# Corner additions merged, node-block sums woven into the softmax, block numbers read ahead of waits

**Profiler page.** The page is one execution under the profiler, slowest core; times in us unless marked ns, Lnnn a source line. Parts: engine busy times, 40 slices in busy tenths (PEclk is TensorE's granted clock), DMA queues, the critical chain, the costliest instruction groups (busy, mean ns, idle before and its releaser), DMA issues. The chain is left out here.

```text
span 9765.0 us, 138424 instructions
## 1 busy us (share of the span) xinstructions
PE 5661.7 (58%) x33282; PEld 4589.8 (47%) x33411; DVE 6427.1 (66%) x16744; ACT 3322.8 (34%) x7350; POOL 5680.0 (58%) x5785
## 2 busy tenths in 40 slices
PE   4333265555777775777774666666555555763333
PEld 3111154444655553666664666666434444433333
DVE  7555577774422222898897888888567777666666
ACT  0000043332144451222224777777442222332221
POOL 2777577773077772766663555555147766037776
PEclk8655556565577875666665555555565555875555
DMA  7332222223577772333346999999332223898887
GB/s 214 135 135 82 69 75 77 75 76 95 177 272 274 268 274 58 93 90 90 90 87 231 351 355 350 354 351 356 116 115 53 51 50 50 288 324 262 262 262 223
DMA packets 894562, 1760.01 MB, mean 180 GB/s; under 512 B 486979, under 2 KB 487288, under 8 KB 889897
## 3 DMA queue, kind: packets, MB, share of 16 engines
q0 software_dynamic: 317952, 1023.05, 33.1%
q1 hardware_dynamic: 537384, 598.27, 18.4%
q10 hardware_dynamic: 39168, 138.04, 3.6%
HBM read 1150.36 MB, written 611.50 MB: 180 GB/s over the span
## 5 line engine op out<-in xcount | busy, mean ns | idle before, releaser
L1706 POOL DMA_INDIRECT got<-corners,now x1664 | 1689.8, 1016 | 1518.1 <-DVE now L1696 645.1
L1706 POOL DMA_INDIRECT got<-node_rows,now x1664 | 1613.4, 970 | 1052.6 <-DVE now L1691 509.2
L1706 POOL DMA_INDIRECT got<-patches,now x832 | 796.3, 957 | 608.0 <-DVE now L1696 358.3
L2477 PE MATMUL sum_p<-msg_s,hot_s 128*128 128x64 f32 x3328 | 734.2, 422 | 508.3 <-DVE msg_s L1952 508.3
L902 POOL DMA_INDIRECT d_rows<-row x832 | 825.5, 992 | 302.0 <-issue 243.5
L2477 PEld LDWEIGHTS sum_p<-msg_s,hot_s 128*128 128x128 f32 x3328 | 717.7, 332 | 514.2 <-issue 514.2
L659 POOL DMA_INDIRECT s_rows<-row_now,pos_i x784 | 754.0, 962 | 272.4 <-issue 205.8
L2033 PE MATMUL acc_p<-msg,hot_s 128*128 128x32 f32 x1664 | 376.3, 402 | 683.4 <-DVE msg L1960 683.4
L1749 DVE TENSOR_TENSOR a<-a,sum_p 128x64 f32 x832 | 183.9, 221 | 776.3 <-issue 406.2
L2033 PEld LDWEIGHTS acc_p<-msg,hot_s 128*128 128x128 f32 x1664 | 362.8, 330 | 697.6 <-issue 697.6
L1646 ACT COPY z<-made_p 128x384 f32<-128x384 f32 x1225 | 499.3, 505 | 541.2 <-PE made_p L1622 459.7
(11 more groups left out here) (424 smaller groups left out, 13460.6 us busy)
## 6 DMA issues: line engine op xcount, KB each, us to landing
corners<-z SPq DMA_DIRECT2D x245, 960.0 KB
corners<-z SPq DMA_DIRECT2D x98, 864.0 KB
d_rows<-empty ACTq DMA_DIRECT2D x32, 1586.0 KB
row<-d_rows SPq DMA_DIRECT2D x104, 488.0 KB
corners<-z SPq DMA_DIRECT2D x49, 672.0 KB
s_rows<-empty ACTq DMA_DIRECT2D x32, 962.0 KB
row<-s_rows SPq DMA_DIRECT2D x104, 296.0 KB
got<-node_rows,now POOLq DMA_INDIRECT x1664
```

What stands on the lines that cost most here:

```text
L1706: pool.indirect_dma_start(out=to[b][:, t, :], out_offset=None, in_=table, in_offset=bass.IndirectOffsetOnAxis(ap=indices.now[b][:, t:t + 1 ...
L2477: m = nc.tensor.matmul(sum_p[b2][:, t, :], hot_s[b2][:, t, :], msg_s[b2][:, n, t, :], start=n == 0, stop=n == 1)
```

**Old kernel.**

- time, median of 3 runs (lowest to highest): 9763.52 us (9756.72 to 9765.53)
- the profiled execution: its time, its span: 9766.86 us, 9765.0 us
- VectorE (DVE) busy: 6427.1 us, 66%
- TensorE (PE) busy: 5661.7 us, 58%
- GpSimd (POOL) busy: 5680.0 us, 58%
- ScalarE (ACT) busy: 3322.8 us, 34%
- message phase, 5900 to 6000 us: DVE, ACT busy: 83.47 us, 72.49 us

**Task.**

```python
# attention: one message per edge, two heads of 32 features
alpha = ee / jnp.maximum(denom[dst], 1e-09)
msg = jax.nn.softmax(en * r_feat * alpha, axis=-1)
g_agg = jax.ops.segment_sum(msg, dst, num_segments=n)
g_sum = jnp.sum(g_agg, axis=1)
...
# spline convolution: 8 weighted corners per edge, summed by node
gathered = z[col[:, None] * K + idx]
msg = jnp.einsum('es,eso->eo', basis, gathered)
out = jax.ops.segment_sum(msg, row, num_segments=N)
```

**Patch.**

`Corners.halves` adds the corner pairs in two instructions of 1024 elements per partition instead of four of 512, and the last pair sum in one instead of two. In the message phase the 8 block additions and the softmax of a group become one function: additions 0 to 3 stand between the softmax's steps, 4 to 7 behind it, and each wait names the instruction that it needs. In six phases (turn, second sum, tent, spline, score, message) the register load and the copies of the block numbers are placed ahead of the waits that precede their use; in the tent phase the copies then serve both uses.

```diff
+    def step(self, ins):
+        ins.then_inc(self.sem, 1)
+        self.n += 1
+        return self.n
+
+    def until(self, n):
+        self.eng.wait_ge(self.sem, n)
...
+def blocks_of(k, eng):
+    return [block_of(k, eng, t) for t in range(T)]
...
@@ turn phase (DVE); the second sum phase alike
+                        load_blocks(k, dve, k.of_src, g - 1)
+                        now = blocks_of(k, dve)
                         dve.wait_ge(summed, g + 1)
-                        load_blocks(k, dve, k.of_src, g - 1)
                         for t in range(T):
-                            to = at_block(sums, block_of(k, dve, t))
+                            to = at_block(sums, now[t])
...
@@ tent phase (PE); turn, spline, score and message phases alike
                         load_blocks(k, pe, k.of_src, g)
+                        now = blocks_of(k, pe)
                         pe.wait_ge(copied, g + 1)
                         for t in range(T):
-                            m = nc.tensor.matmul(here_p[:, t, 0:D_IN], turned_s[:, t, :], at_block(t16, block_of(k, pe, t)),
+                            m = nc.tensor.matmul(here_p[:, t, 0:D_IN], turned_s[:, t, :], at_block(t16, now[t]),
...
-                            m = nc.tensor.matmul(at_block(acc, block_of(k, pe, t)), hot_s[b2][:, t, :], msg[b2][:, t, :],
+                            m = nc.tensor.matmul(at_block(acc, now[t]), hot_s[b2][:, t, :], msg[b2][:, t, :],
...
@@ Corners
+    def beside(self, g, a, d):
+        C, span = self.C, Convolution.SPAN
+        return window(g[:], (a * 15 + d) * C, [(span * C, T), (3 * C, 2), (1, C)])
+
+    def facing(self, g, b):
+        C, span = self.C, Convolution.SPAN
+        return window(g[:], b * 3 * C, [(15 * C, 2), (span * C, T), (1, C)])
...
-        for n in range(4):
-            to = corner(at, n // 2, n % 2, 0, 1)
-            m = dve.tensor_tensor(to, to, corner(at, n // 2, n % 2, 1, 1), ALU.add)
+        for a in range(2):
+            to = self.beside(at, a, 0)
+            m = dve.tensor_tensor(to, to, self.beside(at, a, 1), ALU.add)
         c.after(m)
-        for a in range(2):
-            m = dve.tensor_tensor(msg[:, a].unsqueeze(2), corner(at, a, 0, 0, 1), corner(at, a, 1, 0, 1), ALU.add)
-        return m
+        return dve.tensor_tensor(msg[:], self.facing(at, 0), self.facing(at, 1), ALU.add)
...
@@ message phase (DVE)
-                def softmax(g, b):
-
+                def sums_and_softmax(g, b):
+
+                    ex, b2 = prod[b % 4], b % 2
+                    load_blocks(k, dve, k.of_src, g)
+                    now = blocks_of(k, dve)
+
+                    def add(t):
+                        to = at_block(shift, now[t])
+                        return c.step(dve.tensor_tensor(to, to, sum_p[b2][:, t, :], ALU.add))
+
+                    dve.wait_ge(summed_s, g + 2)
+                    added = add(0)
                     dve.wait_ge(exped, g + 2)
-                    ex, b2 = prod[b % 4], b % 2
-                    c.after(dve.tensor_reduce(total[:], per_head(ex), AX.X, ALU.add))
-                    c.after(dve.reciprocal(total[:], total[:]))
-                    c.after(dve.tensor_tensor(per_head(ex), per_head(ex), last(total[:], D_IN), ALU.mult))
+                    made = c.step(dve.tensor_reduce(total[:], per_head(ex), AX.X, ALU.add))
+                    c.until(added)
+                    added = add(1)
+                    c.until(made)
+                    made = c.step(dve.reciprocal(total[:], total[:]))
+                    c.until(added)
+                    added = add(2)
+                    c.until(made)
+                    made = c.step(dve.tensor_tensor(per_head(ex), per_head(ex), last(total[:], D_IN), ALU.mult))
+                    c.until(added)
+                    added = add(3)
+                    c.until(made)
                     dve.tensor_tensor(msg_d[b2][:], ex[:, :, 0:D_IN], ex[:, :, D_IN:], ALU.add).then_inc(based_d, 1)
-
-                def add_sums(g, b2):
-                    dve.wait_ge(summed_s, g + 2)
-                    load_blocks(k, dve, k.of_src, g)
-                    for t in range(T):
-                        to = at_block(shift, block_of(k, dve, t))
-                        c.after(dve.tensor_tensor(to, to, sum_p[b2][:, t, :], ALU.add))
+                    for t in range(4, T):
+                        c.until(added)
+                        added = add(t)
+                    c.until(added)
...
-                        add_sums(g - 1, 1 - b2)
-                        softmax(g - 1, b + 3)
+                        sums_and_softmax(g - 1, b + 3)
```

More of the change, by code:

```diff
@@ L867, in _ @@
                         for t in range(T):
-                            m = nc.tensor.matmul(feat_p[:, t, :], turned_s[:, t, :], at_block(h16, block_of(k, pe, t)), start=True, stop=True)
+                            m = nc.tensor.matmul(feat_p[:, t, :], turned_s[:, t, :], at_block(h16, now[t]), start=True, stop=True)
                         m.then_inc(picked, 1)
@@ L1743, in group_of @@
                     one_hot(dve, hot_d[b2][:], column16[:], k.lo_d[:, tiles(g)]).then_inc(hot, 1)
+                    load_blocks(k, dve, k.of_dst, g - 1)
+                    now = blocks_of(k, dve)
                     dve.wait_ge(summed, g + 1)
-                    load_blocks(k, dve, k.of_dst, g - 1)
                     for t in range(T):
-                        to = at_block(dest, block_of(k, dve, t))
+                        to = at_block(dest, now[t])
                         c.after(dve.tensor_tensor(to, to, sum_p[1 - b2][:, t, :], ALU.add))
@@ L2211, in base @@
                 load_blocks(k, pe, k.of_dst, g)
+                now = blocks_of(k, pe)
                 pe.wait_ge(copied, g * 2 + 2)
                 for t in range(T):
-                    to = feat[:, bass.ds(block_of(k, pe, t), 1), D_HID:].rearrange("p a f -> p (a f)")
+                    to = feat[:, bass.ds(now[t], 1), D_HID:].rearrange("p a f -> p (a f)")
                     m = nc.tensor.matmul(dst_p[:, t, :], turned_s[:, t, :], to,
@@ L2456, in sums @@
                     for t in range(T):
-                        m = nc.tensor.matmul(at_block(acc, block_of(k, pe, t)), hot_d[b2][:, t, :], msg_d[b2][:, t, :],
+                        m = nc.tensor.matmul(at_block(acc, now[t]), hot_d[b2][:, t, :], msg_d[b2][:, t, :],
                                              start=False, stop=False)
@@ L2485, in _ @@
                 c = Chain(dve, own)
-                def softmax(g, b):
-                    dve.wait_ge(exped, g + 2)
-                    ex, b2 = prod[b % 4], b % 2
-                    c.after(dve.tensor_reduce(total[:], per_head(ex), AX.X, ALU.add))
-                    c.after(dve.reciprocal(total[:], total[:]))
-                    c.after(dve.tensor_tensor(per_head(ex), per_head(ex), last(total[:], D_IN), ALU.mult))
-                    dve.tensor_tensor(msg_d[b2][:], ex[:, :, 0:D_IN], ex[:, :, D_IN:], ALU.add).then_inc(based_d, 1)
-                def add_sums(g, b2):
-                    dve.wait_ge(summed_s, g + 2)
-                    load_blocks(k, dve, k.of_src, g)
-                    for t in range(T):
-                        to = at_block(shift, block_of(k, dve, t))
-                        c.after(dve.tensor_tensor(to, to, sum_p[b2][:, t, :], ALU.add))
+                def sums_and_softmax(g, b):
+                    ex, b2 = prod[b % 4], b % 2
+                    load_blocks(k, dve, k.of_src, g)
+                    now = blocks_of(k, dve)
+                    def add(t):
[3 more added lines that the diff above has]
+                    added = add(0)
+                    dve.wait_ge(exped, g + 2)
+                    made = c.step(dve.tensor_reduce(total[:], per_head(ex), AX.X, ALU.add))
[10 more added lines that the diff above has]
+                    c.until(made)
+                    dve.tensor_tensor(msg_d[b2][:], ex[:, :, 0:D_IN], ex[:, :, D_IN:], ALU.add).then_inc(based_d, 1)
+                    for t in range(4, T):
+                        c.until(added)
+                        added = add(t)
+                    c.until(added)
                 cells(dve, c, 0)
@@ L2533, in _ @@
                         dve.scalar_tensor_tensor(below[b2][:], alpha[b2][:], -1.0, flat(a.most), ALU.mult, ALU.mult).then_inc(weighed, 1)
-                        add_sums(g - 1, 1 - b2)
-                        softmax(g - 1, b + 3)
-                add_sums(G - 1, (G - 1) % 2)
-                softmax(G - 1, G - 1)
+                        sums_and_softmax(g - 1, b + 3)
+                sums_and_softmax(G - 1, G - 1)
                 dve.wait_ge(summed_d, G + 3)
```

**Estimate beforehand.** The prediction took VectorE's order to pace the message phase, with a second loop through the softmax and exponentials limiting the gain. Sum: 9763.5 - 55 (message phase) - 10 (tent phase), about 9700 us, between 9640 and 9756 us.

**Outcome.** Run time stayed within half a per cent, down by 0.47%.

| | before | after |
|---|---|---|
| time, median (lowest to highest), us | 9762.99 (9756.72 to 9770.88), 8 runs | 9719.42 (9704.37 to 9725.75), 8 runs |
| ratio to before, 95% interval | | 0.9953 (0.9942 to 0.9964) |
| the profiled execution's span, us | 9765.0 | 9714.8 |
| mean period of the message phase, us per group | 16.35 | 15.90 |

A forecast was written before the change was run, and what follows sets the result against it.

The forecast's parts named there:

- VectorE paces the message phase, and saves about 0.9 us per group: Message phase: VectorE's order sets the pace, one softmax per 15.9 us; its own path shortens by some 0.9 us per group.
- the forecast was 0.25: Message phase: merged corner additions, with the last pair sum, were estimated to save 0.25 us per group.
- eight gaps between block additions: Message phase, VectorE: 112 us idle between additions; four of eight gaps fall under softmax steps, about 0.6 us per group.
- A second loop, from softmax over attention sums, one-hot matrix and exponentials back to softmax, limits what comes through: Message phase: this loop takes 14.65 of the 15.9 us, so not all of VectorE's saving comes through.
- That loop grows to about 15.3 us, because three additions now lie inside it: Message phase: three additions of 0.22 us before the softmax's result lengthen the second loop from 14.65 to about 15.3 us.
- An ordinary group gains 0.5 us, one in four gains 0.9: Message phase: ordinary groups gain near 0.5 us; only those with more VectorE work, one in four, gain the full 0.9.
- it was put at 55 us: Message phase: the forecast's total saving, 55 us over 104 groups.
- The transfers may take a little back: Message phase: transfers at a share of 0.93, leaving about 7%, may take back a little of the gain.
- A slower kernel, if each woven addition keeps its register work of 0.15 us exposed: Message phase: the second loop would grow to about 16.0 us, the time to 9785 us; slower had chance 0.07.
- The tent phase saves 10 us: Tent phase: VectorE waited 112.8 us for TensorE's picked rows; earlier block numbers might save 10 us.
- Turn, second sum and spline phases keep their time: Turn, second sum and spline phases: paced by GpSimd's gathers and scatters, which do not change, so no gain.

**Why the gain was real but smaller than VectorE's saving.**

The main cause: in the message phase VectorE set the pace before, and its own path became about 1.0 us per group shorter. Of these 104 us, 47 us stayed as time (the period fell from 16.35 to 15.90 us over 104 groups) and 57 us went into waits of the softmax for ScalarE's exponentials inside the loop (before there were none). Some 46 of the 57 us arose where the attention sums, which read the softmax's result, stood behind the spline sums in TensorE's order; the other 12 us arose where nothing delayed them and the way over TensorE and ScalarE simply took longer than VectorE's. The measured time fell by 43.6 us, where 65 us were forecast: 10 of the missing 21 us were expected of the tent phase, about 8 of the message phase.

- **VectorE paces the message phase, and saves about 0.9 us per group.** Right, a little low: the loop body holds four groups, so it makes four turns from one softmax to the next, and the two that ended without a wait became 1.12 and 1.05 us shorter. With the corner additions merged alone the kernel took 9745.38 against 9767.54 us, 22.2 us, or 0.21 us per group; the forecast was 0.25. With the additions woven into the softmax alone it took 9734.01 us. The forecast counted eight gaps between block additions; the trace before has seven per group (735 for 105 softmaxes), which leaves its 0.6 us for four of them as it is.
- **A second loop, from softmax over attention sums, one-hot matrix and exponentials back to softmax, limits what comes through.** Right: the change put VectorE ahead of it. With the attention sums moved into the middle of the spline sums the changed kernel took 9675.83 us, and with half of the exponentials left out 9659.05 us. By different engines, both take away most of the wait: 11.9 and 5.1 us of it are left in the loop.
- **That loop grows to about 15.3 us, because three additions now lie inside it.** This step failed. The additions ran under the softmax's own steps, and `msg_d`, the softmax's result, came only 0.08 us later after the softmax's start (2.24 against 2.16 us). Where TensorE was free, in two of the four turns, it took 14.5 us, as before. In the other two the softmax came so early that the attention sums stood behind 7.06 us of spline sums in TensorE's order, and started 2.3 and 2.8 us after their operand was ready (0.3 to 0.4 us before the change). One of the two has the index arithmetic of four groups on VectorE, which took longer still, so nothing was lost there; the other grew from 15.88 to 16.69 us. With the attention sums moved into the middle of the spline sums only that turn shortened, to 14.86 us. The Trainium skill states this order in "PSUM — Partial Sum Buffer", section "Engine vs sequencer instructions": matmuls start and complete in program order. The trace agrees: the attention sums began at 6046.55 us, within 0.2 us of the end of the spline sums that began at 6039.69 us and ran 7.06 us.
- **An ordinary group gains 0.5 us, one in four gains 0.9.** The mean came near by another split, which was luck: the four turns changed by -1.1, -0.5, +0.8 and -1.1 us, a mean of -0.45 us. The forecast's split by itself gives 0.6 us, 62 us over 104 groups; it was put at 55 us. Its loop was read off one turn, with 1.2 us to spare before the softmax; the turn that follows the index arithmetic had only 0.56 us to spare, and there the gain did stop at 0.46 us.
- **The transfers may take a little back.** They did not: in one stretch of the phase their share stood at 0.93 before and after, in another at 0.92 before, 0.94 after and 0.97 with the attention sums moved, where the kernel was faster still, with 16.0 us of waits for gathers against 15.0 us in the changed kernel.
- **A slower kernel, if each woven addition keeps its register work of 0.15 us exposed.** This did not come about: the woven additions started 0.02 to 0.08 us before the step ahead of them had ended. The 9785 us named for it do not follow from a loop of 16.0 us either: 0.1 us more than the 15.9 us before gives some 10 us over 104 groups, about 9774 us.
- **The tent phase saves 10 us.** Mis-sized: it saved nothing. VectorE's wait for TensorE's picked rows (products with one-hot matrices that pick each edge's node row) went from 112.8 to 108.2 us, but the phase stayed at 1127 us. The earlier block numbers brought TensorE nothing there: ahead of these products its idle time that ended with ScalarE's copies was 124.4 us before and 124.1 us after. By the trace GpSimd's gathers pace the phase, eight of 0.94 us with 0.30 us between them, about 10.0 us in most groups; in others GpSimd waits for VectorE's row numbers, 75.6 us in all, before and after alike. No run tried this by itself. Before, first and last gather stood here (the tile's view: least, median and longest ns, first to last start in us):

```profile
L1706 POOL DMA_INDIRECT got<-patches,now x832: 938/944/1266, 7189.7 to 8310.0; - x167
```

and after:

```profile
L1720 POOL DMA_INDIRECT got<-patches,now x832: 938/944/1264, 7139.9 to 8260.2; - x167
```

  Both spans are 1120.3 us.
- **Turn, second sum and spline phases keep their time.** Right, each within 1 us.
- **A cost that the forecast left out.** The new function ends with a wait for its last block addition. The first corner product of the next group used to be issued during the softmax's last step, with 12.0 us of idle time for its issue in the whole phase; now it stands 47.3 us behind that addition. What this alone costs in time was not tried.

The Trainium skill, in "Perfetto Trace Analysis", section "Identifying the Most-Contended Engine", says to optimize the engine of the highest occupancy first. Of the compute engines VectorE was that one before, busy 83.5 of 100 us in the message phase, and shortening it did help; but the larger part of its saving became a wait, and about as much again (from 9719.42 to 9675.83 us) came from an order on TensorE, busy 65 of 100 us. Whether that order alone would help the kernel before was not tried; there the attention sums started at most 0.4 us after their operand.

**What to carry to other kernels.**

When the pacing engine is made faster, measure the next loop at each position of the loop body, not on the average, and ask which in-order queue the earlier result will now meet: work that arrives while a long run ahead of it is under way waits for the rest of that run. Where a short, urgent group of instructions stands behind a long one, splitting the long one at its middle can help: here it gave as much again as the whole change. Small instructions that follow each other with gaps can be hidden between the steps of an unrelated chain on the same engine: here three additions of 0.22 us made the softmax 0.08 us longer.

**What the runs showed of the hardware.**

- Dependent additions at a register's block number followed each other with 0.15 us of idle time, while dependent steps at fixed addresses (the softmax's) had 0.03 to 0.04 us. Two steps of the softmax factors, addressed by the loop counter's register, had 0.17 and 0.14 us (18.0 and 14.7 us over 104 groups). Between the steps of the other chain the additions' gap vanished: they started 0.02 to 0.08 us before the end of the step ahead. No run changed the addressing alone.
- Reading a block's eight numbers and copying them ahead of the wait did not shorten the way to the first addition: from the softmax factors' end to it 0.72 to 0.81 us passed before and 0.92 to 0.98 us after (medians of the four turns), with no other engine waited for. It is paid once per group, and the gaps between the later additions fell only from 0.15 to 0.14 us.
- Two additions of 1024 elements per partition took 2.36 us in a row, four of 512 took 2.50 us.
